# Moving x's lower half beside its upper half, and a small float32 matmul ahead of each v projection

### What is the reference?

```python
def reference(x, Wk, bk, Wq, bq, Wv, bv, W_r, W_k, W_v, mu_r, mu_k):    # x is (16, 512, 256), float32
    xn = _layernorm(x, axis=-1)
    # causal attention over xn
    k, q, v = xn @ Wk.T + bk, xn @ Wq.T + bq, xn @ Wv.T + bv
    scores = jnp.where(causal, q @ k.T * 256 ** -0.5, -inf)
    a = softmax(scores) @ v
    # channel mix over xn
    xr = mu_r * xn + (1 - mu_r) * x_prev
    xk = mu_k * xn + (1 - mu_k) * x_prev
    f = sigmoid(xr @ W_r.T) * (square(relu(xk @ W_k.T)) @ W_v.T)
    return x + a + f
```

### What was edited?

Two unused tiles around `x_lo` go (96 and 32 floats a partition), so that `x_lo` moves by 384 bytes to lie right behind `x_hi`, and all tiles behind move by 512 bytes. In `project_v` a float32 matmul of the identity with its first 32 columns is issued ahead of the first tile, into columns that the first tile's own matmul then overwrites. It runs 16 times.

```diff
+    LEAD = 32
...
         x_hi = sb("x_hi", [P, NC, S], F32R)
-        sb("filler_xl", [P, 96])
         x_lo = sb("x_lo", [P, NC, S], F32R)
-        sb("filler_x", [P, 32])
         x_first, t_first = sb("x_first", [P, NC, P]), sb("t_first", [P, NC, P])
...
                         pe.wait_ge(tanh_ready, 2 * b - 1 + i // 2)
+                    if i == 0:
+
+                        nc.tensor.matmul(psum[:, V_BANK[0], 0:LEAD], ident[:, :], ident[:, 0:LEAD], start=True, stop=True)
                     last = three_passes(tile_of(V_BANK, i), [
```

### What did one profiled run look like?

One profiled execution on the slowest core, in us unless ns is written; L12 is line 12 of the kernel. 1 busy time (PEld: TensorE's weight loads), 2 busy tenths in 40 slices (PEclk: granted clock), 3 DMA queues, 4 the chain that ended last, 5 costly groups with the idle time before them and its releaser, 6 DMA issues.

```text
span 354.1 us, 7104 instructions
## 1 busy us (share of the span) xinstructions
PE 348.5 (98%) x2441; PEld 325.0 (92%) x2441; DVE 308.8 (87%) x672; ACT 271.1 (77%) x609; POOL 212.4 (60%) x178
## 2 busy tenths in 40 slices
PE   8999899999999999999999999999999999999996
PEld 6899899999899999989999998999999999999996
DVE  3799998989989899999989999898899989687855
ACT  4889779595977959697795968779597887958650
POOL 5474838295682839558283855828486582747551
PEclk9999999999999999999999999999999999999999
DMA  8606554685774758485565847657673744646003
GB/s 253 191 33 148 177 134 141 191 195 138 149 204 122 188 170 193 121 188 155 156 171 179 186 128 165 182 148 176 180 166 89 158 143 125 174 131 136 0 2 118
DMA packets 130291, 53.15 MB, mean 150 GB/s; under 512 B 108618, under 2 KB 126544, under 8 KB 130256
## 3 DMA queue, kind: packets, MB, share of 16 engines
q1 hardware_dynamic: 129552, 52.18, 56.1%
q10 hardware_dynamic: 544, 0.52, 0.6%
q0 software_dynamic: 160, 0.01, 0.0%
HBM read 27.14 MB, written 25.56 MB: 149 GB/s over the span
## 4 chain that ended last, share of the span: by engine, by line
PE 91%; ACT 4%; DMA 1%; POOL 1%; issue 1%; DVE 1%; DVEq 0%; POOLq 0%
PE psum L298 29%; PE psum L300 29%; PE psum L299 29%; PE psum L418 2%; DMA bias_rows<-in_L_attn_bv 1%; PE psum L380 1%; ACT probs L618 1%; POOL act_lo L950 1%; PE psum L366 1%; ACT prevr L543 1%; POOL bias_rows L880 0%; PE psum L341 0%; PE psum L443 0%; ACT xn L554 0%; POOL act L946 0%
## 5 line engine op out<-in xcount | busy, mean ns | idle before, releaser
L935 POOL TENSOR_TENSOR x_all<-x_all,gate 128x512 f32<-128x512 f32 x30 | 38.7, 1312 | 90.2 <-DVE x_all L813 90.2
L618 ACT ACTIVATE probs<-psum,neg_max 128x512 f32<-128x512 f32 (+1 forms) x64 | 33.5, 526 | 35.4 <-DVE neg_max L793 35.4
L906 POOL TENSOR_TENSOR mixk_lo<-mixk,mixk_hi 128x1024 fp32r<-128x1024 f32 x15 | 36.2, 2414 | 20.9 <-ACT mixk_hi L561 20.9
L298 PE MATMUL psum<-v_hi,pT_hi 128*128 128x256 f32 x160 | 45.6, 285 | 0.0
L299 PE MATMUL psum<-v_lo,pT_hi 128*128 128x256 f32 x160 | 44.3, 277 | 0.0
L300 PE MATMUL psum<-v_hi,pT_lo 128*128 128x256 f32 x160 | 44.2, 276 | 0.0
L950 POOL TENSOR_TENSOR act_lo<-act,act_hi 128x512 fp32r<-128x512 f32 x31 | 39.4, 1293 | 0.0
L906 POOL TENSOR_TENSOR mixr_lo<-mixr,mixr_hi 128x1024 fp32r<-128x1024 f32 x16 | 38.2, 2390 | 1.1 <-ACT mixr_hi L561 1.1
L298 PE MATMUL psum<-w_hi_vf,act_hi 128*128 128x256 f32 x128 | 35.6, 278 | 1.2 <-POOL act_lo L950 1.2
L946 POOL TENSOR_TENSOR act<-relu 128x512 f32<-128x512 f32 x32 | 32.7, 1042 | 5.7 <-ACT relu L625 5.7
L298 PE MATMUL psum<-w_hi_v,x_hi 128*128 128x256 f32 x128 | 35.6, 278 | 0.0
(11 more groups left out here) (129 smaller groups left out, 1258.3 us busy)
## 6 DMA issues: line engine op xcount, KB each, us to landing
prob_rows<-probs SPq DMA_DIRECT2D x15, 640.0 KB, 2.9
raw_w<-prob_rows SPq DMA_DIRECT2D x60, 160.0 KB, 4.2
x_all<-in_L_attn_x SPq DMA_DIRECT2D x15, 512.0 KB, 4.5
out<-x_all SPq DMA_DIRECT2D x15, 512.0 KB, 4.1
xn_rows<-xn SPq DMA_DIRECT2D x14, 512.0 KB, 2.6
raw_qk<-xn_rows SPq DMA_DIRECT2D x56, 128.0 KB, 3.3
x_all<-in_L_attn_x SPq DMA_DIRECT2D x2, 256.0 KB, 4.2
out<-x_all SPq DMA_DIRECT2D x4, 128.0 KB, 1.7
```

What stands on the lines that cost most here:

```text
L298: nc.tensor.matmul(dst, s_hi, m_hi, start=(n == 0), stop=False)
L618: nc.scalar.activation(probs[:, PROB_AT[i]:PROB_AT[i] + (i + 1) * P], score_tile(i, (i + 1) * P), ACT.Exp, bias=neg_max[:, i:i + 1], accum ...
L906: nc.gpsimd.tensor_tensor(lo[:, :, :], whole[:, :, :], f32(hi[:, :, :]), ALU.subtract).then_inc(lo_ready, 1)
L935: nc.gpsimd.tensor_tensor(x_all[:, b % SLOTS, two, :], x_all[:, b % SLOTS, two, :], gate[b % 2][:, two, :], ALU.add).then_inc(y_ready, 1)
```

### What were the times without the change?

| | before |
|---|---|
| median of 3 runs | 355.47 us (355.41 to 355.92) |
| the profiled execution's own time | 355.94 us |
| its span in the trace | 354.1 us |
| PE busy | 348.5 us (98%), 2441 records |
| DVE / ACT / POOL busy | 308.8 / 271.1 / 212.4 us |
| granted TensorE clock, mean | 1.000 |
| PE in the chain that ended last | 91% |

### What did the forecast say?

The prediction took TensorE as the bound, busy 348.5 of 354.1 us. Lead cost 1.9 us, less 0.7 us from v and 0.4 us from t, gave +0.8 us: 356.3 us, range 354.2 to 358.2 us.

### What happened to the run time?

The edit hardly moved the run time (+0.48%).

| | before | after |
|---|---|---|
| median of 6 runs each, same comparison | 355.94 us (355.41 to 356.27) | 357.57 us (357.18 to 357.97) |
| ratio, with its 95% interval | | 1.0048 (1.0036 to 1.0059) |
| the profiled execution's own time | 355.94 us | 357.84 us |
| its span in the trace | 354.1 us | 356.1 us |
| granted TensorE clock, mean | 1.000 | 1.000 |

A forecast was written before the change was run, and what follows sets the result against it.

The forecast's parts named there:

- TensorE is the bound, so the added matmul lengthens the span directly.: Whole kernel: TensorE is busy 348.5 of 354.1 us, so only a closer pace of the matmuls can pay for added time.
- The lead costs between 0.057 us, by its columns, and 0.228 us, by its loads; 0.12 us was taken, 1.9 us in all.: Ahead of v: 0.057 us if columns set the price, up to 0.228 us if two loads cannot hide; 16 cost about 1.9 us.
- The lead ends the slow start of v, which returns 0.7 us.: First nine v matmuls, 0.119 us each against 0.114: ending this returns about 0.045 us per sequence, 0.7 us in all.
- The address brings t to the pace of keys, worth 0.9 us, of which half was counted.: t's matmuls, 2.79 us against keys' 2.73: without the filler 15 sequences return 0.9 us; 0.4 us counted.
- the scores, which the prediction left open: Scores, where x is stationary: may move either way with the addresses; no size given, only a wider range.

### Why was the prediction right, and which terms were mis-sized?

The main cause of the loss is the price of the added float32 matmul, the lead: 0.226 us for each of 16, 3.6 us in all, on an engine that is busy for 98% of the span. Against the kernel before only 1.6 us came back: 0.7 us because v lost its slow start, the first nine of its 24 matmuls, which were 0.119 us apart where the others were 0.114 us (summed over the 16 sequences, lead and v take 48.61 us, less 3.6, against 45.69 us for v alone), 0.7 us in t and 0.2 us in the scores. The sum, +2.0 us, is the difference of the two profiled spans; the timed runs differ by 1.7 us, where the prediction had 0.8 us.

- *TensorE is the bound, so the added matmul lengthens the span directly.* Right: the stages that changed on TensorE add up to the whole difference.
- *The lead costs between 0.057 us, by its columns, and 0.228 us, by its loads; 0.12 us was taken, 1.9 us in all.* This is the term that was mis-sized. It measured 0.226 us, the upper bound. With 128 columns in place of 32 the distance from the lead to the second v matmul was still 0.34 us; one fp32r matmul of 32 columns, with one load in place of two, lengthened v by 0.11 us, and a second one by another 0.11 us. The price is 0.11 us for each record with its load, and the columns did not enter it, at 32 or at 128. The loads behind one another start 0.11 us apart, so the load is the likely part; no run changed the load alone.
- The Trainium skill, page "TensorE: Matmul & The Clock Gate", section "LDWEIGHTS (loading the stationary operand)", gives a load's time as its columns divided by 1.2, in ns: an estimate of 107 ns for 128 columns, 213 ns for the two of a lead. The traces agree, with 0.11 us and 0.226 us.
- *The lead ends the slow start of v, which returns 0.7 us.* Right: 0.7 us against the kernel before, and 23 v matmuls at 0.114 us behind the lead.
- *The address brings t to the pace of keys, worth 0.9 us, of which half was counted.* Right in kind and too small: t gave 0.7 us, and the scores, which the prediction left open, 0.2 us. With the lead alone, at the old addresses, t stayed at 44.8 us.

So the direction and the terms held, with the cost 1.7 us and the returns 0.5 us larger than forecast. What the prediction had wrong is how the two parts of the change act on each other, and there luck helped. It took the address change for a gain by itself. Alone it made the kernel slower, 356.70 us against 355.74 us: t and the scores gave back 1.2 us, but the slow pace of v, 0.118 us a matmul, which ended after nine v matmuls before, now ran through all of v (+0.8 us) and all of the channel mix (+1.5 us). No term of the prediction had this loss; it does not show in the whole change only because the lead, added against the slow start of v, ended it in both stages. With an fp32r lead in its place, which cost half as much and ended nothing, the kernel took 358.68 us, outside the forecast range of 354.2 to 358.2 us. The lead alone, at the old addresses, took 358.53 us. Were their costs independent, the two ratios, 1.0028 and 1.0076, would make 1.0104; together they measured 1.0048, since the lead ends the pace that the address change prolongs. On top of the address change the lead thus costs 0.20% by these ratios, some 0.7 us, and not the 2.8 us that it costs at the old addresses.

What ends the pace is settled in part. Two fp32r matmuls, with the same number of records and the same 0.34 us to the second v matmul, did not end it (channel mix 2.83 us); the float32 lead did, with 32 and with 128 columns (2.72 us). It is thus neither the delay nor the number of loads. That it is the float32 type is not shown, since the float32 lead also reads another tile, the identity, where the fp32r leads read x and the v weights. In the kernels with the slow channel mix attention, behind a float32 score tile with quite other operands, runs at 0.114 us a matmul, which fits the type; but gates quicken after six matmuls with nothing put in. Their stationary halves have 384 unused bytes between them, as x's had before the change. The halves of the channel mix lie side by side, as x's do after it, and the channel mix kept whichever pace v ended with. So with the filler between them the slow pace ended by itself and without it the pace stayed, in these three stages; why is open, and no record shows the state that the pace hangs on.

### What carries over to other kernels?

Do not price a small matmul by its columns: here 32 cost as much as 128. Where TensorE is the bound, count its records and the loads that nothing hides, 0.11 us each in this kernel. A slow start measured in one stage may belong to that layout only, as v's did; after a change of addresses read the pace of the next stages too, since it can be carried into a stage whose own operands did not move. When a change has two parts, run each alone: here each cost time, and together they cost less than the lead alone.

### What did the runs show of the hardware that was not expected?

- Matmuls of 256 fp32r columns ran at two steady paces, 0.113 and 0.118 us, at the same granted clock of 1.00, the upper of its two levels, and the slow one lasted over 48 matmuls, from one stage into the next.
- Moving x_lo by 384 bytes, with all other tiles in place, shortened a matmul of 512 columns in t from 0.233 to 0.228 us (44.77 to 43.94 us over the t stages) and prolonged the slow pace of what followed. A float32 lead of the identity ended that pace, two fp32r leads of x and the v weights with the same delay did not.
- A float32 matmul of 32 columns cost as much as one of 128, 0.23 us, with two records and two loads; an fp32r one of 32 columns, with one of each, 0.11 us.
